# The value matmuls of four key tiles: one place in a slot, or four

**Profiler page.** One profiled execution on the slowest core, in us unless ns is written; L12 is line 12 of the kernel. 1 busy time (PEld: TensorE's weight loads), 2 busy tenths in 40 slices (PEclk: granted clock), 3 DMA queues, 4 the chain that ended last, 5 costly groups with the idle time before them and its releaser, 6 DMA issues. The chain is left out here.

```text
span 477.2 us, 8320 instructions
## 1 busy us (share of the span) xinstructions
PE 409.9 (86%) x2673; PEld 308.0 (65%) x2673; DVE 304.4 (64%) x661; ACT 254.4 (53%) x514; POOL 156.2 (33%) x240
## 2 busy tenths in 40 slices
PE   2699799996489889999889998899998749999993
PEld 1588578775367756676576765666664348787782
DVE  4867378674379767877658676587652125597642
ACT  2445153453425777777847767477656413555441
POOL 2327064364310431325303143132222203354542
PEclk9999899999569999999999999999999978999996
DMA  8600000000000000000000000000000000011011
GB/s 244 185 1 1 3 1 0 1 0 1 1 0 1 3 3 2 3 2 4 3 1 1 1 1 1 0 3 3 1 3 3 0 3 1 2 44 44 0 44 44
DMA packets 9071, 7.89 MB, mean 17 GB/s; under 512 B 2384, under 2 KB 8656, under 8 KB 9040
## 3 DMA queue, kind: packets, MB, share of 16 engines
q1 hardware_dynamic: 9040, 7.48, 5.1%
HBM read 5.12 MB, written 2.10 MB: 15 GB/s over the span
## 5 line engine op out<-in xcount | busy, mean ns | idle before, releaser
L800 DVE TENSOR_REDUCE mneg<-bank 128x2 f32<-128x256 f32 (+2 forms) x192 | 109.6, 597 | 64.2 <-PE bank L532 62.6
L993 ACT ACTIVATE pT<-bank 128x512 f32<-128x512 f32 x160 | 93.6, 596 | 34.0 <-PE bank L559 33.4
L1101 POOL TENSOR_TENSOR hl<-hf,hh 128x512 fp32r<-128x512 f32 (+1 forms) x48 | 62.1, 1299 | 102.4 <-ACT hh L929 102.3
L1131 POOL TENSOR_SCALAR_AFFINE_SELECT pT<-pT 128x512 f32<-128x512 f32 x64 | 40.5, 644 | 144.9 <-ACT pT L993 144.8
L921 ACT ACTIVATE sg<-bank,s_gu 128x512 f32<-128x512 f32 (+1 forms) x48 | 33.2, 691 | 87.3 <-PE bank L338 77.5
L336 PE MATMUL bank<-xh,guh 128*128 128x512 f32 x176 | 72.3, 411 | 7.9 <-issue 7.9
L338 PE MATMUL bank<-xl,guh 128*128 128x512 f32 x176 | 71.3, 405 | 0.0
L718 DVE SCALAR_TENSOR_TENSOR hf<-bank,s_gu,sg 128x512 f32<-128x512 f32 (+1 forms) x48 | 35.5, 746 | 38.5 <-PE bank L338 22.7
L336 PE MATMUL bank<-dh,hh 128*128 128x256 f32 (+1 forms) x192 | 51.3, 297 | 7.6 <-POOL hl L1101 6.9
L532 PE MATMUL bank<-causal_b,ident_b 128*128 128x128 bf16 (+1 forms) x192 | 48.7, 254 | 0.0
L340 PE MATMUL bank<-dh,hl 128*128 128x256 f32 (+1 forms) x192 | 48.3, 281 | 0.0
(11 more groups left out here) (126 smaller groups left out, 712.5 us busy)
## 6 DMA issues: line engine op xcount, KB each, us to landing
out_dram<-X SPq DMA_DIRECT2D x4, 512.0 KB, 3.0
X<-L_attn_x_dram SPq DMA_DIRECT2D x1, 1536.0 KB, 8.7
qst<-hl SPq DMA_DIRECT2D x64, 4.0 KB
pT<-L_ffn_wq_down_dram SPq DMA_DIRECT2D x1, 704.0 KB, 7.9
pT<-L_ffn_wq_gate_dram SPq DMA_DIRECT2D x1, 640.0 KB, 4.6
pT<-L_ffn_wq_up_dram SPq DMA_DIRECT2D x1, 640.0 KB, 6.2
X<-L_attn_x_dram SPq DMA_DIRECT2D x1, 512.0 KB, 5.8
pT<-L_attn_Wq_dram SPq DMA_DIRECT2D x1, 256.0 KB, 8.6
```

The lines of the kernel that those rows point to most:

```text
L800: dve.tensor_reduce(dst, acc[:, 0:keys * len(heads)].rearrange("p (a k) -> p a k", k=keys), AX.X, ALU.max, negate=True).then_inc(smax_done, 1)
L993: act.activation(pT[:, g % 2, i, :], p_bank[w % P_BANKS][:, :], ACT.Exp, scale=float(HD) ** -0.5).then_inc(exp_done, 1)
L1101: pool.tensor_tensor(hl[0:rows, i, :], hf[0:rows, i % 2, :], hh[0:rows, i, :].bitcast(F32), ALU.subtract).then_inc(hl_done, 1)
L1131: pool.affine_select(out=view, in_=view, compare_op=ALU.is_ge, fill=0.0, base=0, pattern=[[0, count], [1, P]], channel_multiplier=-1).then ...
```

**Old kernel.**

- median of three runs (lowest to highest): 478.4 us (476.77 to 479.84)
- the profiled execution: its time, its span: 478.91 us, 477.2 us
- granted clock, mean of the span: 0.952
- PE busy: 409.9 us, 86%
- DVE busy: 304.4 us, 64%
- ACT busy: 254.4 us, 53%
- exponentials (ACT L993): 160 of 596 ns each, 93.6 us
- value block, its first start to the next start on PE, kt = 0, 1, 2, 3: 1.00, 0.78, 0.57, 0.35 us

**Reference program.**

```python
b, t, c = x.shape                       # 4, 512, 256
q = (x @ Wq).reshape(b, t, 16, 16).transpose(0, 2, 1, 3)
k = (x @ Wk).reshape(b, t, 4, 16).transpose(0, 2, 1, 3)
v = (x @ Wv).reshape(b, t, 4, 16).transpose(0, 2, 1, 3)
q, k = rope(q), rope(k)
k, v = jnp.repeat(k, 4, axis=1), jnp.repeat(v, 4, axis=1)
scores = jnp.einsum('bhqd,bhkd->bhqk', q, k) / 4
scores = jnp.where(causal, scores, lowest)
attn = softmax(scores)
y = jnp.einsum('bhqk,bhkd->bhqd', attn, v)     # the value matmuls
return y.transpose(0, 2, 1, 3).reshape(b, t, c) @ Wproj
```

**Change tried.** The value matmuls of all four key tiles of group g-3 are issued at step 5 of the slot. Before, key tiles 0, 1, 2 and 3 were issued at steps 3, 5, 7 and 9. Nothing is added or left out.

```diff
-VALUES_AT = [3, 5, 7, 9]
+VALUES_AT = 5
@@ iteration(b) of TensorE
-                        if i in VALUES_AT and live(b, slot - 3):
-                            values(b, slot - 3, VALUES_AT.index(i))
+                        if i == VALUES_AT and live(b, slot - 3):
+                            for kt in range(NT):
+                                values(b, slot - 3, kt)
```

**Forecast.** The prediction took PE to bound the middle of the attention. Saving 4.3 us of entries and little of 6.2 us of fixed block time, less 0.5 us of waits, it gave 474.5 us, between 467 and 481.

**After the run.** Slower: a run takes 1.2% more time than it did.

The kernel with the four value blocks in one place took 484.39 us (median of four runs, 483.74 to 485.36). The kernel before took 477.58 us beside it (476.1 to 479.84). The ratio is 1.012, with a 95% interval of 1.0089 to 1.0151, so the change made the kernel slower by a little over 1%. The profiled execution took 484.24 us, with a span of 482.5 us.

What follows compares the result with a forecast made beforehand.

Steps and rivals of the forecast that it cites:

- PE bounds the attention, and its saving counts in full: Middle of the attention: PE busy for all of 20.00 us, so its change counts in full if DVE and ACT keep up.
- Three entries a slot are saved, 4.3 us, and little of the fixed part of a block: Value matmuls, 16 slots: three entries of 0.09 us saved per slot, 4.3 us; little of 6.2 us more for fixed parts.
- The burst costs 0.5 us of waits: Value work in one place, about 2.7 us: DVE mostly follows, PE waits in rotary or normalizing slots, 0.5 us taken off.
- The other side: 0.7 us of waits in each slot, 11 us in all: Behind each slot's burst: 0.7 us waiting for DVE or ACT, 11 us less 4.3 saved, 485 us; slower by over 1%: 0.20.

**Why the prediction was wrong.**

The prediction was 474.5 us, a gain, and the kernel took 484.4 us, outside the range of 467 to 481 us.

**PE bounds the attention, and its saving counts in full.** This is the step that failed. It rested on a stretch of 20 us in which PE was busy throughout. That stretch holds the second and third slot of a batch, not the last slot and not the drain (the last groups, behind the last scores). There PE was not the bound, and the place of a block counted, not its length: from step 2 of the last slot to step 2 of the next, 21.25 us became 23.60 us in the second batch and 21.30 us became 23.68 us in the third, and the drain went from 32.45 to 34.59 us. In the rest of the attention the saving did not count in full either. PE was busy for all of the 12.73 us from step 2 of the first slot of the third batch; after the change it was busy there for 12.07 us, and the interval took 13.05 us. So an engine that is busy throughout a stretch can have others close behind it. The other 12 intervals together took 157.0 us, for 157.9 before.

**Three entries a slot are saved, 4.3 us, and little of the fixed part of a block.** This step said that three of four changes into the 32-column matmuls fall away, and with them some 0.09 us each. The mechanism was right and its size too small. One block of all four tiles takes 2.29 us to the next start, the four alone took 2.70 us, and with three entries of 0.09 us 0.68 us a slot is saved, 10.9 us of PE's time in 16 slots. The part of a block that doesn't depend on its width, 0.13 us, was saved as well, three times a slot. The Trainium skill (TensorEngine Tiling (Array Packing), Key Properties) says that changing the tiling mode drains TensorE. The 0.41 us into a value block, against 0.32 us between full-width matmuls, agrees with it, and the kernel now changes over and back once in a slot rather than four times.

**The burst costs 0.5 us of waits.** The burst is the value work in one place, in which VectorE and ScalarE get nothing new. Its price was far too small, and it left out that the block of key tile 0 had filled a wait. PE's wait for ScalarE's copy of the maxima alone grew from 1.6 to 7.3 us, and the waits for exponentials, maxima and rotary work by about 2 us each.

**The other side: 0.7 us of waits in each slot, 11 us in all.** The time that this rival gave, 485 us, was met, but by luck. It set 11 us of waits against 4.3 us saved. Both were too small: up to 10.9 us were saved, and against them stood 12.4 us more outside PE's busy time and about 3.2 us of two falls of the clock. Nor is the loss spread evenly: two last slots and the drain hold it, and in the other slots waits took most of what was saved.

**The main cause.** The change took the value block of key tile 0 away from step 3, where it had filled a wait. It stood there between the transposes of the maxima and the output transposes, which write the same bank and so wait for ScalarE to copy the maxima. In the last slot of a batch that copy comes late, as it stands behind casts that wait for VectorE's rotation. The block filled 1.00 us of this time for nothing. With the block gone from there PE idled for 1.99 us in place of 0.80 us, did the block later, and after the idle stretch its clock was granted at 0.50 for about 3.4 us, which cost another 1.6 us. The last slots of the second and third batch took 2.35 and 2.38 us more. With key tile 0 put back at step 3 in the last slot of each batch alone, and all else merged, the kernel took 479.2 us, a ratio of 1.001 to the kernel before in place of 1.012. That is 5.3 us of the loss. With key tile 0 alone moved away from step 3, and the others left where they were, the kernel was slower by 0.7% (482.6 us). And with key tile 0 computed once more at step 3 of the last slots, all four blocks staying at step 5, the wait was 0.81 us, the clock stayed at 1.00 in these slots, and the kernel took 482.8 us, less than the changed one with 4 us of work more.

**The second cause.** In the drain the burst left ScalarE idle for 1.92 us at a time, where it had idled for 0.41 and 0.20 us between the value blocks. With the drain as before as well, the kernel took 476.6 us, a ratio of 0.9946, faster than the kernel before. So the saving on PE is real, 0.5% or 2.6 us at the end, once the two places are left alone. PE is busy for 8.7 us less in that kernel (401.2 and 409.9 us), so most of the saving is still lost. Its trace shows where: from step 2 of the first slot of the third batch PE works 12.06 us where it worked 12.73, but the interval takes 13.04 us, with waits of 0.56 us for ScalarE's copy of the maxima and 0.42 us for VectorE's maxima that the kernel before doesn't have. What each of these waits costs was not separated by a run.

**The later blocks.** With key tile 0 left at step 3 and the other three together at step 5, PE was busy for 7.8 us less than before (402.1 and 409.9 us), and yet the kernel took 478.7 us, a ratio of 0.999. So moving the blocks of steps 7 and 9 cost about what it saved. With all four blocks moved to step 3 the copy was covered, and the kernel still took 485.2 us. There the last slots were 0.8 us faster than before, and the loss stood in the drain (37.8 us for 32.45) and in a wait of 1.41 us for VectorE's maxima at the end of the interval behind the last slot, with another fall of the clock.

**What to carry to other kernels.**

Ahead of moving work of a busy engine, look at what that engine waits for right behind the work in every kind of slot, the last slot of a loop and the drain above all, and not in one busy stretch of the middle. A block that stands in front of a wait is free up to the length of the wait, and merging it away with others turns its whole length into cost, even where the merge saves switches. Nor does a stretch in which the engine is busy throughout show that its saving will count: the others may be close behind it. On TensorE count also that an idle stretch made longer by a microsecond can bring a stretch at half clock behind it.

**What the runs showed of the hardware.**

The clock fell where it had not fallen before, when one microsecond of work was gone from a wait. In the kernel before PE worked for 2.20 us of the 3 us ahead of the end of the wait, and the granted clock stayed at 1.00. In the changed kernel it worked for 1.01 us of 3 us and the clock was 0.50 (1.2 GHz) right behind it. With a block of 1.0 us added in that place, which computes nothing that is used, the clock stayed at 1.00 in the last slots, and the kernel was faster by 1.6 us by the medians, 2.6 us by the ratios to the kernel before. The Trainium skill (TensorE: Matmul & The Clock Gate, Part 1: The HAM clock gate) says that the gate sets the clock by how busy TensorE has been. These traces agree with it. But idle stretches of the same length don't always bring a fall: in the last slot of the first batch PE waited for an exponential for 1.24 us in the changed kernel and the clock stayed at 1.00, while in the kernel with key tile 0 alone moved it waited there for 1.24 us and the clock fell at 175 us. Nor does it take one long wait: in the drain of the kernel with all four blocks at step 3 it fell at about 371 us behind four waits of 0.20 to 0.47 us.

Four value blocks in a row take 2.29 us where apart they take 2.70 us, with the same 32 records: the fixed 0.13 us of a block is not paid between two blocks of the same shape in the array.
